# Eighty attention jobs on one core: a ring of PSUM banks for scores, sums folded into the value pass, fixed engine orders

### Which function is being tuned?

```python
s = jnp.einsum('bqhd,bkhd->bhqk', q, k) * scale          # 128 queries, 128 or 77 keys
s = jnp.where(mask, s, jnp.finfo(s.dtype).min)           # attentions 0 and 1 only
a = jax.nn.softmax(s, axis=-1)
o = jnp.einsum('bhqk,bkhd->bqhd', a, v)
...
x = x + gate * (o @ W_out)                                # then a layer norm, the next projection
```

### Which lines change?

- `big` holds the transposed scores alone. Everything else on PE, the quarter scores of a job, its turned maxima, its value product and all projections, takes one of four banks `ring` in PE's order. The scores of a job come in four quarters of four heads, each with its own maximum, about a job ahead.
- The values carry a column of ones: one pass of 16 matmuls over the heads gives products and sums, where there were two. VectorE transposes the result, inverts the sums for four jobs at once (`invert`), POOL multiplies (`divide`), VectorE transposes back. `P`, `mhl` and the turned maxima have two buffers.
- Masks are added by matmuls on the head group's own 32 rows: four of 32 x 32 per group (attention 0), one of one row (attention 1).
- POOL applies the norm, VectorE did.
- In the last layer the q and k weights are multiplied into one, and `out_w` into `e_w2`; the router's three-row product, its transposes, the experts' transposes and the output product go. The gate is `tanh`.
- Each engine has an order of its own, written out; loads of the start are cut and ordered anew.

```diff
-        lin = ps("lin", [128, 2, 512])
+        ring = ps("ring", [128, NB, 512])
         big = ps("big", [128, 4, 512])
-        avp = ps("avp", [128, 512])
-        mtp = ps("mtp", [128, 1024], BF16)
...
-        P = sb("P", [128, H, T])
+        P = sb("P", [128, 2, H, T])
+RING = {item: n for n, item in enumerate(i for i in PE_ORDER if i[0] not in ("st", "su"))}
+NB = 4
...
+            def take(item):
...
+                n = RING[item]
+                if n >= NB:
+                    pe.wait_ge(ring_free[n % NB], n // NB)
...
-                pe.wait_ge(st_free, job_turn(j, half, 2))
-                for g in (2 * half, 2 * half + 1):
...
-                        mm(o, identb[:], mqk[:].unsqueeze(1).broadcast_to([128, 4, T]), start=True, stop=False)
...
-                    i = mm(o, qb[s][r, b * T:(b + 1) * T], kbm[r, j % 2, :, 0:kw], start=(a > 1), stop=True)
-                i.then_inc(s_full, 1)
+                take(item)
+                o = at(item)[:, 0:4 * kw].rearrange("p (h k) -> p h k", h=4)
+                if a == 0:
+                    for c in range(4):
+                        q = slice(32 * c, 32 * c + 32)
+                        mm(o[q], identb[r, r], mqk[r, c, :].unsqueeze(1).broadcast_to([32, 4, T]), start=True, stop=False,
+                           skip_group_check=True)
+                elif a == 1:
+                    r1 = slice(32 * g, 32 * g + 1)
+                    mm(o, oneb[r1, 0:T], mcb[r1, (s * GB + b) * C:(s * GB + b + 1) * C].unsqueeze(1).broadcast_to([1, 4, C]),
+                       start=True, stop=False, skip_group_check=True)
+                give(item, mm(o, qb[s][r, b * T:(b + 1) * T], kbm[r, j % 2, :, 0:kw], start=(a > 1), stop=True,
+                              skip_group_check=True))
...
-                for hh in range(4):
-                    for g in range(4):
-                        w = Vp[s][0:kw, b, 4 * g + hh, :] if part == 0 else onesp[0:kw, hh, :]
-                        i = mm(avp[32 * g:32 * g + 32, part * T:(part + 1) * T], w,
-                               P[0:kw, 4 * g + hh, :], start=(hh == 0), stop=(hh == 3), skip_group_check=True)
+                take(item)
+                for i in range(2):
+                    for t in range(2):
+                        for g in range(4):
+                            h = 4 * g + 2 * i + t
+                            i_ = mm(at(item)[32 * g:32 * g + 32, i * T:(i + 1) * T], Vp[(j // GB) % 2][0:kw, b, h, :],
+                                    P[0:kw, j % 2, h, :], start=(t == 0), stop=(t == 1), skip_group_check=True)
+                give(item, i_)
...
-                v.reciprocal(rden[:], avp[:, T:2 * T]).then_inc(rden_ready, 1)
-                dve.wait_ge(rden_ready, n)
-                v.tensor_tensor(oT[s][:, b * T:(b + 1) * T], avp[:, 0:T], rden[:], ALU.mult).then_inc(av_free, 1)
+                v.transpose(avt[p % 2][:, :, b * 128:(b + 1) * 128],
+                            at(item)[:, 0:256].rearrange("p (i q) -> p i q", i=2)).then_inc(free(item), 1)
+            def invert(p):
...
+                v.reciprocal(rv[p % 2][:].rearrange("p i n t -> p (i n) t"), sums).then_inc(nr_done, 1)
+            def turn_back(p):
...
+                v.transpose(oT[s][:], avm[p % 2][:]).then_inc(nt_done, 1)
...
+            def divide(p):
...
+                    i_ = nc.gpsimd.tensor_tensor(o, v, r, ALU.mult)
...
+                for b in range(GB):
+                    i = nc.gpsimd.tensor_scalar(dst[0:t, b, :], src[0:t, b, :], mv[s][0:t, o, b, 0:1],
+                                                rstd[s][0:t, o, 1, b:b + 1], ALU.subtract, ALU.mult)
...
-                    linear(st, s, "q", [(wblk("q3"), h)], N)
...
-                    anchor = tab[:, T_COND, s * GB:(s + 1) * GB].unsqueeze(2).broadcast_to([128, GB, T])
-                    linear(st, s, "lg", [(rw[:, 0, :], h), (rw[:, 1, :], ev), (rw[:, 2, :], anchor)], N, m=3)
...
-                    tokens(st, s, "y", [oT[s][:]], [wblk("ow3")], R_OUT)
```

More of the change, by code:

```diff
@@ L130 @@
[L130 to L164, removed]
@@ L167 @@
[L167 to L180, removed]
@@ L182, in lin_bank, with program @@
[L182 to L196, removed]
+def program(text):
+    return [tuple(int(x) if x.isdigit() else x for x in word.split(":")) for word in text.split()]
+PE_ORDER = program("""
+l0:t:0 u:mods:0 p0:kb:0 p0:ka:0 p0:qa:0 p0:qb:0 p0:v:0 u:g0:0 u:g1:0 u:bias:0 st:0 s:0:0 s:0:1 s:0:2 s:0:3 s:1:0 s:1:1
@@ L203 @@
-QB_ORDER = [(int(u[0][1:]), s) for kind, u, s in UNITS if kind == "B" and u[0][0] == "p" and u[1] == "q"]
+GATE_OF = {"o0": 0, "o1": 1, "m0": 2, "o3": 3, "m1": 4}
+GATE_USES = [(i[0], i[2]) for i in DVE_ORDER if i[0] in GATE_OF and i[1] == "y"]
 NGB = 4
[L205 to L214, removed]
@@ L308, in build @@
-        row, row_left, row_left2 = (hid[0][0:NR, 4, i * D:(i + 1) * D] for i in range(3))
+        WS = hid2[1][:].rearrange("p c n -> p (c n)")[:, 0:NSW * 128].rearrange("p (k d) -> p k d", d=128)
+        vcol = hid2[0][:, 4, 0:3 * NR].rearrange("p (c r) -> p c r", r=NR)
+        vcol_e = hid2[0][:, 4, 32:32 + NR]
+        row, row_left, row_left2 = (hid2[0][0:NR, 4, 128 + i * D:128 + (i + 1) * D] for i in range(3))
+        turned_w = [hid2[0][:, 5 + i, :].rearrange("p (k d) -> p k d", d=128) for i in range(2)]
@@ L330, in build @@
+        w_ld = [sem(f"w_loaded{i}") for i in range(4)]
         gate_rows_out = sem("gate_rows_out")
@@ L503, in _ @@
+            for item in POOL_ORDER:
+                if item[0] == "kb":
+                    keys(item[1])
+                elif item[0] == "qm":
+                    queries(item[1])
+                elif item[0] == "nm":
+                    divide(item[1])
+                else:
+                    norm(int(item[0][1:]), item[2])
         @block.scalar
         def _(act):
-            act.wait_ge(cond_in, 16 * NCOND)
-            nc.scalar.activation(scondT[:], condT[:], ACT.Silu).then_inc(silu_done, 1)
@@ L518, in _, with weights @@
-            act.wait_ge(consts_in, 16 * NCONST)
-            act.wait_ge(tab_done, 1)
-            def copy_out(st, s, job, dst, src, bias=None):
-                lin_ready(act, st, s, job)
+            def weights(i):
+                a, b = W_CUTS[i], W_CUTS[i + 1]
+                act.dma_start(W[:, a:b, :], w_in[:, a:b, :]).then_inc(w_ld[i], 16)
+            weights(0)
+            for dst, src in ((cosT[:], cos_in), (sinT[:], sin_in)):
+                act.dma_start(dst, src).then_inc(consts_in, 16)
@@ L523, in copy_out @@
+            act.wait_ge(cond_in, 32)
+            nc.scalar.activation(scondT[:], condT[:], ACT.Silu).then_inc(silu_done, 1)
+            act.wait_ge(x_in_s[0], 16)
+            for i in range(1, 4):
+                weights(i)
+            def copy_out(item, dst, src, bias=None):
+                full(act, item)
                 kw = {} if bias is None else {"bias": bias}
-                nc.scalar.activation(dst, src, ACT.Identity, **kw).then_inc(lin_free[lin_bank(st, s, job)], 1)
+                nc.scalar.activation(dst, src, ACT.Identity, **kw).then_inc(free(item), 1)
@@ new lines, in unload @@
+            def unload(j):
+                item, p, b = ("av", j), j // GB, j % GB
+                full(dve, item)
+                if b == 0 and p >= 2:
+                    dve.wait_ge(nm_done, p - 1)
+                v.transpose(avt[p % 2][:, :, b * 128:(b + 1) * 128],
+                            at(item)[:, 0:256].rearrange("p (i q) -> p i q", i=2)).then_inc(free(item), 1)
+            def invert(p):
+                taken(dve, ("av", p * GB + GB - 1))
+                hold(dve)
+                sums = avt[p % 2][:].rearrange("p i (n c) -> p (i n) c", c=32)[:, :, 16:18]
+                v.reciprocal(rv[p % 2][:].rearrange("p i n t -> p (i n) t"), sums).then_inc(nr_done, 1)
@@ new lines, in mixture @@
+                    taken(dve, ("x3", "g", s))
+                    taken(dve, ("x3", "e2", s))
+                    hold(dve)
+                    v.scalar_tensor_tensor(out=oT[s][:], in0=hid[s][:, 0, :], scalar=1.0,
+                                           in1=xn[s][:].rearrange("p b d -> p (b d)"), op0=ALU.add, op1=ALU.mult).then_inc(y3, 1)
+                    dve.wait_ge(y3, one)
+                    x = xs[s][:].rearrange("p b d -> p (b d)")
+                    v.scalar_tensor_tensor(out=x, in0=oT[s][:], scalar=0.5, in1=x, op0=ALU.mult,
+                                           op1=ALU.add).then_inc(x_ready[s], 1)
@@ new lines, in _ @@
+            for item in DVE_ORDER:
+                st, part, *_ = item
+                if st == "mx":
+                    maximum(part, item[2])
+                elif st == "tr":
+                    turn(part)
+                elif st == "t1":
+                    unload(part)
+                elif st == "nr":
+                    invert(part)
+                elif st == "nt":
+                    turn_back(part)
+                elif st == "first":
```

(128 more changed lines are left out.)

1140 lines of the change are left out of this document (613 added, 527 removed), and 6 rows, old and new, of the table CHAINS.

### What did one profiled run look like?

One profiled execution on the slowest core, in us unless ns is written; L12 is line 12 of the kernel. 1 busy time (PEld: TensorE's weight loads), 2 busy tenths in 40 slices (PEclk: granted clock), 3 DMA queues, 4 the chain that ended last, 5 costly groups with the idle time before them and its releaser, 6 DMA issues.

```text
span 908.0 us, 21329 instructions
## 1 busy us (share of the span) xinstructions
PE 764.2 (84%) x9226; PEld 464.0 (51%) x9226; DVE 464.4 (51%) x1102; ACT 356.9 (39%) x570; POOL 201.4 (22%) x239
## 2 busy tenths in 40 slices
PE   5588888898789988788879888888899898887787
PEld 4245445354454555455545555564456654474455
DVE  3556766456734665546553564555645546133322
ACT  0032422443225342532424342524366533834543
POOL 1222324032310333213232321412321121000000
PEclk9989999798859996889966986988999969998999
DMA  8300000000000000000000000000000000000000
GB/s 315 105 1 14 2 13 14 1 14 12 14 1 2 13 14 14 2 1 25 2 13 1 13 13 2 3 13 1 13 1 1 13 2 2 1 1 12 0 1 24
DMA packets 15332, 16.13 MB, mean 18 GB/s; under 512 B 1833, under 2 KB 13108, under 8 KB 14856
## 3 DMA queue, kind: packets, MB, share of 16 engines
q1 hardware_dynamic: 14572, 10.72, 3.9%
q10 hardware_dynamic: 668, 4.05, 1.2%
HBM read 13.66 MB, written 1.09 MB: 16 GB/s over the span
## 4 chain that ended last, share of the span: by engine, by line
PE 65%; ACT 17%; DVE 13%; issue 3%; DMA 1%; POOL 0%; SPq 0%; POOLq 0%; DVEq 0%; ACTq 0%
PE avp L1019 17%; PE lin L902 13%; ACT P L547 10%; PE lin L915 10%; PE big L994 9%; PE big L970 3%; DVE xn L703 2%; DVE mhl L746 2%; PE big L1002 2%; PE lin L924 2%; DVE bst L690 2%; PE big L963 1%; PE big L987 1%; DVE oT L771 1%; PE big L990 1%
## 5 line engine op out<-in xcount | busy, mean ns | idle before, releaser
L547 ACT ACTIVATE P<-big 77x1024 f32<-77x1024 f32 (+1 forms) x160 | 154.7, 1018 | 309.4 <-PE big L1002 309.3
L746 DVE TENSOR_REDUCE mhl<-big 128x8 bf16<-128x616 f32 (+1 forms) x160 | 151.5, 963 | 111.1 <-PE big L970 110.4
L487 POOL TENSOR_TENSOR qm<-qT,hm 128x512 f32<-128x512 f32 x80 | 87.5, 1094 | 211.0 <-PE big L1002 110.9
L902 PE MATMUL lin<-hT,W 128*128 128x512 f32 x184 | 114.5, 712 | 12.3 <-ACT hid L581 5.8
L994 PE MATMUL big<-qm,kT 32*77 32x512 f32 (+1 forms) x640 | 106.8, 742 | 0.0
L1019 PE MATMUL avp<-P,Vp 77*32 77x128 f32 (+1 forms) x2560 | 103.6, 312 | 1.2 <-DVE Vp L713 1.2
L1019 PE MATMUL avp<-P,onesp 77*32 77x128 f32 (+1 forms) x2560 | 102.2, 310 | 0.0
L1019 PEld LDWEIGHTS avp<-P,Vp 77*32 77x32 f32 (+1 forms) x2560 | 76.4, 124 | 34.0 <-issue 28.7
L970 PE MATMUL big<-kbm,qb 32*128 32x308 bf16 (+1 forms) x320 | 55.9, 359 | 39.4 <-ACT P L547 38.7
L454 POOL TENSOR_SCALAR rstd<-mv 128x4 f32<-128x4 f32 (+1 forms) x36 | 8.4, 233 | 363.8 <-DVE mv L694 363.6
L1019 PEld LDWEIGHTS avp<-P,onesp 77*32 77x32 f32 (+1 forms) x2560 | 85.7, 127 | 2.4
(11 more groups left out here) (150 smaller groups left out, 875.8 us busy)
## 6 DMA issues: line engine op xcount, KB each, us to landing
gring<-gate_rows SPq DMA_DIRECT2D x20, 256.0 KB, 3.3
W<-in_w ACTq DMA_DIRECT2D x2, 1152.0 KB, 12.1
hid<-in_ws SPq DMA_DIRECT2D x2, 832.0 KB, 5.7
W<-in_w ACTq DMA_DIRECT2D x1, 1088.0 KB, 7.5
x<-in_x SPq DMA_DIRECT2D x4, 256.0 KB, 9.2
out<-x SPq DMA_DIRECT2D x4, 256.0 KB, 2.3
ctx<-in_ctx SPq DMA_DIRECT2D x4, 154.0 KB
ctxT<-in_ctxT SPq DMA_DIRECT2D x4, 154.0 KB
```

The lines of the kernel that those rows point to most:

```text
L487: nc.gpsimd.tensor_tensor(qm[:, j % 2], q.broadcast_to([128, 4, T]), mask.broadcast_to([128, 4, T]), ALU.mult).then_inc(qm_ready, 1)
L547: nc.scalar.activation(P[0:kw, 8 * half:8 * half + 8, :], big[0:kw, 2 * half:2 * half + 2, :].rearrange("p g (h q) -> p (g h) q", h=4), AC ...
L746: v.tensor_reduce(mhl[:].rearrange("p (g c) -> p g c", c=32)[:, 2 * half:2 * half + 2, 0:4], big[:, 2 * half:2 * half + 2, 0:4 * kw].rearr ...
L902: i = mm(lin_ap(st, s, job, m)[:, 0:n], w, a, start=(c == 0), stop=(c == len(parts) - 1))
```

### How long did it take before?

| what | before |
| --- | --- |
| median of 3 runs | 904.16 us (898.91 to 904.23) |
| the profiled execution: span | 908.0 us |
| PE busy | 764.2 us (84%) |
| DVE busy | 464.4 us (51%) |
| ACT busy | 356.9 us (39%) |
| POOL busy | 201.4 us (22%) |
| PE busy in the first 45 us | 24.78 us |
| PE busy from 45 to 830 us | 677.0 us (sum of four stretches) |
| PE busy in the last 78 us | 62.4 us |
| TensorE clock granted, by stretch | 0.82 to 0.99 |
| chain that ended last, PE's share | 65% |

### Did it help?

Run time went down by 15.8%.

The changed kernel took 763.94 us (median of 4 runs, 755.97 to 765.50) against 904.19 us before: a ratio of 0.842, with a 95% interval of 0.835 to 0.849. That is 140 us less; the forecast was 189 us less, with a range of 660 to 775 us.

The account below looks back on a forecast made before the run. The prediction took PE to bound the kernel and summed 908 - 102 (sums' pass) - 25 (masks) - 19 (last layer) - 42 (waits) - 10 (start) = 710 us, raised to 715 us for the clock, range 660 to 775 us.

Parts of the forecast that it names:

- PE bounds the run, its work counts nearly one for one: Whole kernel: PE busy 764 of 908 us, jobs queued one after another; matmul time removed during jobs shortens the run nearly equally.
- 102 us for the sums' pass: Second pass over the heads, which makes the sums: it goes, taking 102 us off PE's work.
- 25 us for the masks: Mask matmuls, 71 us: several small ones can run at once, but attention 0 has four times as many; 25 us off.
- 19 us for the last layer: Last layer: q product, router's 512-column product, output product and transposes go; less the folding of weights, 19 us off.
- Half of 85 us of waits: PE's waits for exp, maxima and their turned copy, 85 us: separate banks and scores a job ahead return 42 us.
- 10 us at the start: Start of the run, 45 us with PE busy 25: it may give 10 us.
- The waits that it feared: Ring in PE's order: 320 quarter scores each wait 0.8 us for VectorE's maximum four places back; 256 us return.
- Its 920 us for that case: Run time if the ring's feared waits return 256 us; slower by over 1% had chance 0.04.
- The clock, for which 5 us were added: PE's clock, only 0.82 to 0.84 in the middle: denser work may hold it there; forecast raised from 710 to 715 us.

### Why was the prediction right, and which terms were off?

The changed kernel took 763.9 us where 715 us were forecast, inside the range of 660 to 775 us: faster, as said, but with 140 us gained and not 189 us. The main cause of the gain is that PE's work and its waits both shrank, by 90 and 55 us in the two traces, and both parts were named. The second pass over the heads, which made the sums, went: the passes' busy time fell from 205.8 to 97.3 us. And PE hardly waits between jobs any more: its idle time fell from 143.8 to 89.1 us, PE's waits for exp from 63 us (38.7, 12.6 and 11.7) to 4.1 us at the transposed scores. Taken apart, the kernel before without the sums' pass took 856.8 us against 906.6 us, 50 us less. The part of the waits was tested from one side only: the changed kernel with a wait added as if it had only one buffer of probabilities took 827.3 us against 760.6 us, 67 us more. The separate banks for the transposed scores were not taken back alone, and the two amounts, from different kernels, are no shares of the 140 us.

Point by point, as the sum went:

- *PE bounds the run, its work counts nearly one for one.* In the accounts of the two traces yes: busy time and idle time together give 144.5 us of the two spans' difference. As a rule for one edit no. Leaving out the 102 us pass alone gave 50 us; issuing the value pass twice, 71 us of busy time more in that group, cost 20 us. Part went into waits (13.0 to 27.7 us for the maxima in the first, 12.8 us of idle time used up in the second), part came from the busy time of the other groups, 31 us more in the first at a clock of 0.872 for 0.885, 39 us less in the second at 0.913 for 0.856.
- *102 us for the sums' pass.* By busy time 108.5 us, right.
- *25 us for the masks.* Measured 10.1 us (70.6 to 60.5). The masks of the transposed scores halved, 35.3 to 16.9 us, since all small matmuls of a job stand together there. Those of the quarters grew, 35.3 to 43.6 us: each group's masks are followed at once by that group's own product. In the kernel before, given the same small masks side by side for two groups, those of attention 0 took 14.9 us and not 31.6 us. So the reasoning, several at once, was right, and the price of the new order was missing.
- *19 us for the last layer.* By the rows of the two traces about 4 us. The q product, the output product with its bias row and the experts' transposes give some 14 us, but the router's 512-column product and its transposes (13.8 us) became 64 matmuls of three columns and 32 more for the condition (together 15.8 us, at 0.25 us each), the folding takes 4.4 us, and the score product grew by 3.3 us. Each of the 64 comes with a weight load of its own, 0.19 us by the median, and their busy time of 12.1 us is 0.19 us each: as much as the old product over 512 columns cost in all (12.3 us).
- *Half of 85 us of waits, and 10 us at the start.* 52 us were forecast, 54.7 us measured in all, but that the totals agree is partly luck. Of the 85 us some 76 went and not half (exp to 4.1 us, the maxima before their turn to 1.9 us, the turned copy to 2.1 us); new waits took their place, the largest at the norm's transposes, from 9.4 to 22.1 us. The start gave 3 us and not 10: the first transposed products begin at 41.2 us, where they began at 44.6 us. The last of them starts at 623 us, where it started at 775 us. What follows, with no scores left to compute, took 133 us before (and not the 78 us that are set apart in the profile before) and 140 us after. So the whole gain lies between the first job and the last.
- *Not in the sum at all: the quarters' busy time.* This is the largest term that was missed. The kernel before issued two head groups' products side by side, on their own rows of the array; the change issues a quarter when its bank is free, and often alone. The same 320 products went from 55.9 to 83.5 us of busy time. With 108 pairs issued together again the run took 746.4 us, 17.5 us less than the changed kernel (8 us less at the same clock), the products 70.3 us. The prediction read the ring only as a source of waits. The waits that it feared, 0.8 us for each of 320 quarters, 256 us, didn't come: the largest row of waits for maxima has 4.2 us. Its 920 us for that case don't follow either, 715 + 256 is 971 us.
- *The clock, for which 5 us were added.* It fell from 0.885 to 0.856, so the worry was right and its size too small. The fall is plainest in the first jobs. From 40 to 60 us PE was busy 19.2 us at a clock of 0.54 in the changed kernel, and 15.9 us at 0.83 in the kernel before. In the same window the changed kernel once more had 0.56, with the quarters issued in pairs 0.57, with only the masks of the transposed scores on all 128 rows 0.61, and with pairs and the quarters' masks on 128 rows 0.91, in both versions with that edit. Over the whole run the clock was 0.90 to 0.91 with all masks on 128 rows and 0.89 with only the transposed ones; the kernel before with small masks fell to 0.843 to 0.868. So the form of the masks moves the clock, shown in both kernels. By executions of one kernel (889.0 us at 0.913 and 901.8 us at 0.892 before; 738.4 us at 0.881 and 746.3 us at 0.868 with pairs; 818.5 us at 0.832 and 830.4 us at 0.822 with one buffer) a hundredth of the clock is worth 6 to 12 us, so the fall of 0.029 is worth 17 to 35 us, as an estimate. This isn't a term beside the others: it is inside the busy times of all groups.

Quarters, masks and last layer, 28, 15 and 15 us, explain by busy time 58 us; with 6.5 us more from the value pass and 3 us more from idle time as the other sign, 48.5 us are left, and the forecast missed by 49 us (54 us, without the 5 us added for the clock). Other groups moved too (the transposed products 106.8 to 111.6 us, the subtraction 37.1 to 43.1 us, the 512-column projections 114.5 to 99.9 us with 8 of 184 gone), so the sum is not as close as it looks.

What stays open: why wide masks (on all 128 rows) raise the clock, and why a second value pass does. The runs show that they do, not what the chip looks at. With pairs, all masks wide gave 743.9 us at 0.91, and only the quarters' masks wide 733.9 us at 0.90, in another batch and at the same ratio to the kernel before (0.821), so which of the two is better is open as well. The separate banks themselves were not taken back alone, as the engines' orders rest on them, and a ring of three banks in place of four was not tried.

### What carries over to other kernels?

Before splitting matmuls that use a part of the array's rows so that each has its own bank, look for neighbours that ran side by side: the price is not a wait but the busy time of the group, and taking two banks for two quarters gave back 17.5 us of 764, 8 us of them at the same clock. An edit that takes work from TensorE has to be priced with the clock and the waits beside it. Put one kernel's granted clock next to its time in every comparison, and ask what the work was hiding: with 29 us less of mask work the kernel before got 2.3% slower, and in its trace 11 us more busy time of the others and 17.5 us more idle time (part of it from additional loads at the start) had eaten the gain; with a pass of 102 us left out it got only 50 us faster. And price a wait that comes back in an order that doesn't expect it: one added wait for a buffer between exp and the product that reads it, in 65 of the 80 jobs, cost 67 us.

### What did the hardware show that I had not expected?

- With PE busy 19.2 of 20 us (40 to 60 us) the granted clock was 0.54, and with PE busy all 20 us (80 to 100 us) 0.60. The first is the same in the changed kernel once more (18.8 us at 0.56), the second is not (19.1 us at 0.84). By windows of the changed kernel (us; busy us of each engine; PEclk; DMA share; GB/s):

```profile
40.00:60.00 20.00, 19.18 (x131) 5.33 (x135) 14.82 (x43) 3.45 (x6) 11.43 (x13) 0.54 0.19 56
60.00:80.00 20.00, 19.23 (x260) 7.94 (x256) 15.18 (x45) 5.82 (x6) 19.35 (x25) 0.93 0.01 3
80.00:100.00 20.00, 20.00 (x217) 9.71 (x216) 11.46 (x38) 3.88 (x4) 15.97 (x21) 0.60 0.03 8
```

  From 40 to 60 us the small masks of the quarters of attention 0 and their products, one after the other, are 15.8 us of PE's time. With the quarters issued in pairs and their masks on 128 rows, the same window had 17.7 and 18.1 us of PE busy at 0.91.
- Issuing a group of 97 us twice cost 20 us of the run, with a clock of 0.913 for 0.856.
- Eight mask matmuls of 32 x 32 took 0.62 us where four took 0.61 us, and two 32-row products 0.61 us where one took 0.60 us.
- GpSimd took 817 ns for the norm of 128x128 that VectorE did in 408 ns, and it was no loss for the run: 767.3 us with VectorE, 763.9 and 760.6 us with GpSimd.
